# A graph layer's first stage rebuilt, and distances of edge targets made one pair ahead

### What is the reference?

```python
xn = layernorm(x)                               # x: 6250 x 512 float32
# graph attention over 100000 edges, sorted by dst
el = einsum((xn @ W_src + b_src), attn_l); er = einsum((xn @ W_dst + b_dst), attn_r)   # 8 heads
e = leaky(el[src] + er[dst]); a = softmax of e over the edges of each dst
gnn = segment_sum((xn @ W_val + b_val)[src] * a, dst)
# linear attention with random features, all rows
mix = (phi_q @ (phi_k.T @ V) / (phi_q @ sum(phi_k))) @ Wo
x = x + gnn + mix
# 8 experts of 512 x 512, sinkhorn gates, top 781 rows of each expert
x = x + ffn(layernorm(x))
```

### Which lines change?

From the seventh group on, the x loads of every other group are issued by ScalarE, each after it has copied the transposed tiles. The four rows for the logits go to one partition and TensorE spreads them over 128 by a product with ones; VectorE reads them in PSUM. The table of sources is loaded by GpSimd's queue, after its first lookups; targets, gate weights and chunk heads are loaded by SyncE's queue behind the first load of xT, and the fill of er_starts goes there too. VectorE's first batch of edge lookups comes after the second trip over x, not before the last. In the edge stage each loop step makes the distances of the pair after, then the one-hots of its own pair; distances have eight buffers instead of two. At a block's end the first distances of the next block are made, but its first one-hots only in that block's own code, after the sums were copied; the copy of xn2 moves behind the distances.

```diff
...
         s_prod = R2[:, 10496:12544].rearrange("p (k n) -> p k n", k=KC)
-        s_al = R2[:, 12544:13056]
-        s_ar = R2[:, 13056:13568]
-        s_bs = R2[:, 13568:14080]
-        s_bd = R2[:, 14080:14592]
+        s_rows = R2[0:1, 12544:14592].rearrange("p (r n) -> p r n", r=4)
...
         onehot = [wk(2112 + 128 * s, P) for s in range(2)]
-        absd = [wk(2368 + 128 * s, P) for s in range(2)]
+        absd = work[0:P, 2912:2912 + 8 * P].rearrange("p (s n) -> p s n", n=P)
         iota_f = wk(2624, P)
         one125 = wk(2750, 1)
-        zrow = wk(2752, D)
+        zrow = wk(2752, 160)
         thr = wk(3266, 1)
...
                 if g >= NXI:
+                    if g % 2:
+                        return
                     eng.wait_ge(S["xn_transposed"], g - NXI + 1)
...
                 eng.dma_start(w_q, Wq.rearrange(wv4, p=128)).then_inc(S["proj_params"], 16)
-                eng.dma_start(er_starts.rearrange("(p a r) h -> p a (r h)", p=P, a=16),
-                              blank.unsqueeze(1).to_broadcast([P, 16, 400])).then_inc(S["er_zeroed"], 16)
...
             load_xT(0, 0, None)
+            with nc.allow_non_contiguous_dma(reason="small"):
+                eng.dma_start(gw[:, :, :], gate_w.rearrange("o (k p) e -> p (o k) e", p=128)).then_inc(S["heads_in"], 16)
+                eng.dma_start(smi[0:NCH, 0, 0:1], dst.rearrange("(c r) -> c r", c=NCH)[:, 0:1]).then_inc(S["heads_in"], 16)
+                eng.dma_start(dst_i[:, :], dstT).then_inc(S["heads_in"], 16)
+                eng.dma_start(er_starts.rearrange("(p a r) h -> p a (r h)", p=P, a=16),
+                              blank.unsqueeze(1).to_broadcast([P, 16, 400])).then_inc(S["er_zeroed"], 16)
...
                 eng.wait_ge(val_written[j], 16 * G)
-            eng.wait_ge(S["er_started"], 16 * T)
-            eng.wait_ge(S["chunk_er"], 16)
+            eng.wait_ge(S["er_started"], 16 * T + 16)
             eng.dma_start(er_starts[0:NCH, :], sm[0:NCH, 0, :]).then_inc(S["ert_loaded"], 16)
...
+            eng.dma_start(src_i[:, :], srcT).then_inc(S["idx_loaded"], 16)
             eng.wait_ge(S["row_ready"], 2)
             eng.wait_ge(S["el_written"], 16 * G)
-            eng.wait_ge(S["idx_loaded"], 32)
+            eng.wait_ge(S["idx_loaded"], 16)
...
-            eng.wait_ge(S["heads_in"], 32)
+            eng.wait_ge(S["heads_in"], 64)
             eng.indirect_dma_start(out=sm[0:NCH, 0, :], out_offset=None, in_=er_tab[:, :],
-                                   in_offset=bass.IndirectOffsetOnAxis(ap=smi[0:NCH, 0, 0:1], axis=0)).then_inc(S["chunk_er"], 16)
+                                   in_offset=bass.IndirectOffsetOnAxis(ap=smi[0:NCH, 0, 0:1], axis=0)).then_inc(S["er_started"], 16)
             eng.wait_ge(S["er_zeroed"], 16)
...
+            pe.wait_ge(S["elr_params"], 96)
+            pe.wait_ge(S["row_ready"], 1)
+            for r in range(4):
+                last = mm(ps[:, 4 + r, :], ones[0:1, :], s_rows[:, r, :])
+            last.then_inc(S["rows_spread"], 1)
...
             pe.wait_ge(S["weights_kept"], NB)
+            pe.wait_ge(S["heads_in"], 64)
             zb16 = zrow.bitcast(BF16)
...
             act.dma_start(s_wsrc, W_src.rearrange(wv4, p=128)).then_inc(S["elr_params"], 16)
             act.dma_start(s_wdst, W_dst.rearrange(wv4, p=128)).then_inc(S["elr_params"], 16)
-            for d_, a_ in ((s_al, attn_l.rearrange("h f -> (h f)")), (s_ar, attn_r.rearrange("h f -> (h f)")),
-                           (s_bs, b_src), (s_bd, b_dst)):
-                act.dma_start(d_, a_.partition_broadcast(128)).then_inc(S["elr_params"], 16)
-            act.dma_start(src_i[:, :], srcT).then_inc(S["idx_loaded"], 16)
-            act.dma_start(dst_i[:, :], dstT).then_inc(S["idx_loaded"], 16)
-            with nc.allow_non_contiguous_dma(reason="small"):
-                act.dma_start(gw[:, :, :], gate_w.rearrange("o (k p) e -> p (o k) e", p=128)).then_inc(S["omega_params"], 16)
-                act.dma_start(smi[0:NCH, 0, 0:1], dst.rearrange("(c r) -> c r", c=NCH)[:, 0:1]).then_inc(S["heads_in"], 16)
+            for r, a_ in enumerate((attn_l.rearrange("h f -> (h f)"), attn_r.rearrange("h f -> (h f)"), b_src, b_dst)):
+                act.dma_start(s_rows[:, r, :], a_.rearrange("(a n) -> a n", a=1)).then_inc(S["elr_params"], 16)
             act.wait_ge(S["consts_ready"], 2)
...
                    two(2 * s).rearrange("p b (q n) -> p b q n", q=2), ACT.Copy).then_inc(S["xnT_ready"], 1)
+            def load_x(g, b):
+                act.dma_start(x_in[b][0:P, :, :], by_tile(x)[:, bass.ds(2 * g, 2), :]).then_inc(x_loaded[b], 16)
             def copy_lt(g, s):
...
                     .then_inc(S["elr_ready"], 1)
-            def trip(i):
+            def trip(i, more=True):
                 for b in range(NXI):
                     g = NXI * i + b
                     copy_xT(g, b % 2)
+                    if more and b % 2:
+                        load_x(g + NXI, b)
                     if not isinstance(g, int) or g >= 1:
                         copy_lt(g - 1, (b - 1) % 2)
...
             trip(0)
-            with act.Fori(1, G // NXI) as i:
+            with act.Fori(1, G // NXI - 1) as i:
                 trip(i)
+            trip(G // NXI - 1, False)
             copy_xT(G - 1, 0)
...
             act.wait_ge(S["hi_ready"], 1)
+            def distances(u, c):
+                for s in range(2):
+                    d_ = absd[:, bass.ds(2 * ((u + c) % 4) + s, 1), :].rearrange("p a n -> p (a n)")
+                    fn(d_, iota_f[0:P, :], ACT.Abs, bias=negdst[:, bass.ds(2 * u + s, 1)]).then_inc(S["act_step"], 1)
             def onehots(u, c):
                 for s in range(2):
                     k2 = 2 * (u + c) + s
-                    fn(absd[s][0:P, :], iota_f[0:P, :], ACT.Abs, bias=negdst[:, bass.ds(2 * u + s, 1)]).then_inc(S["act_step"], 1)
+                    d_ = absd[:, bass.ds(2 * ((u + c) % 4) + s, 1), :].rearrange("p a n -> p (a n)")
                     act.wait_ge(S["act_step"], k2 + c + 1)
                     act.wait_ge(S["onehot_free"], k2 + 1)
-                    fn(onehot[s][0:P, :], absd[s][0:P, :], ACT.Relu, scale=-1.0, bias=1.0).then_inc(S["onehot_ready"], 1)
+                    fn(onehot[s][0:P, :], d_, ACT.Relu, scale=-1.0, bias=1.0).then_inc(S["onehot_ready"], 1)
             def copy_xn2(t):
...
                     with act.Fori(lo, hi) as u:
-                        onehots(u + 1, c)
-                if not isinstance(c, int) or c >= 4:
-                    copy_xn2(c - 4)
+                        distances(u + 1, c)
+                        onehots(u, c)
+                onehots(hi, c)
                 fn(iota_f[0:P, :], iota_f[0:P, :], ACT.Identity, bias=one125[0:P, :]).then_inc(S["act_step"], 1)
                 act.wait_ge(S["act_step"], 2 * (hi + c) + 2 + c + 1)
                 if not isinstance(c, int) or c < T - 1:
-                    onehots(hi, c + 1)
+                    distances(hi, c + 1)
+                if not isinstance(c, int) or c >= 4:
+                    copy_xn2(c - 4)
             def copy_sums(c, hi):
...
-            onehots(0, 0)
+            distances(0, 0)
             def last_xn2(c):
...
                 v.wait_ge(S["elr_params"], 96)
+                v.wait_ge(S["rows_spread"], 1)
+                s_al, s_ar, s_bs, s_bd = [ps[:, 4 + r, :] for r in range(4)]
                 for w_, a_, o_ in ((s_wsrc, s_al, 0), (s_wdst, s_ar, H)):
                 for b_, a_, o_ in ((s_bs, s_al, 0), (s_bd, s_ar, H)):
-                    st.done(v.tensor_tensor(out=b_, in0=b_, in1=a_, op=ALU.mult))
-                    st.done(v.tensor_reduce(out=belr[:, o_:o_ + H], in_=b_[0:P, :].rearrange("p (h f) -> p h f", h=H), axis=AX.X, op=ALU.add))
+                    p_ = s_prod[0:P, 0, :]
+                    st.done(v.tensor_copy(p_, b_[0:P, :]))
+                    st.done(v.tensor_tensor(out=p_, in0=p_, in1=a_[0:P, :], op=ALU.mult))
+                    st.done(v.tensor_reduce(out=belr[:, o_:o_ + H], in_=p_.rearrange("p (h f) -> p h f", h=H), axis=AX.X, op=ALU.add))
...
             stats(0, 0, 0)
             trip(0)
-            st.n -= 3 * NXI
-            with v.Fori(1, G // NXI - 1) as i:
+            trip(1)
+            first_edge(0, HALF, S["looked_up_a"])
+            st.n -= 2 * 3 * NXI
+            with v.Fori(2, G // NXI) as i:
                 trip(i)
-            st.end(G // NXI - 1)
-            first_edge(0, HALF, S["looked_up_a"])
-            trip(G // NXI - 1)
+            st.end(G // NXI)
             norm(G - 1, 0)
             first_edge(HALF, T, S["looked_up_b"])
...
-            v.wait_ge(S["idx_loaded"], 32)
-            v.wait_ge(S["er_started"], 16 * T)
-            v.wait_ge(S["heads_in"], 32)
+            v.wait_ge(S["er_started"], 16 * T + 16)
+            v.wait_ge(S["heads_in"], 64)
             v.tensor_scalar(negdst[:, :], dst_i[:, :], -1.0, None, ALU.mult).then_inc(S["negdst_ready"], 1)
             def divide(g, b):
...
```

(4 more changed lines are left out.)

### Where does the old version spend its time?

One profiled execution on the slowest core, in us unless ns is written; L12 is line 12 of the kernel. 1 busy time (PEld: TensorE's weight loads), 2 busy tenths in 40 slices (PEclk: granted clock), 3 DMA queues, 4 the chain that ended last, 5 costly groups with the idle time before them and its releaser, 6 DMA issues.

```text
span 3234.4 us, 47573 instructions
## 1 busy us (share of the span) xinstructions
PE 2586.0 (80%) x10455; PEld 1772.5 (55%) x10456; DVE 1621.9 (50%) x2925; ACT 993.7 (31%) x2564; POOL 2235.5 (69%) x1846
## 2 busy tenths in 40 slices
PE   4749999999999978883588777778778788934998
PEld 2427776677667744442355555556556666723443
DVE  5702222222222248879854555565666666667332
ACT  1302222222222210002355444445545555600111
POOL 7187778777777777787787887777777777400454
PEclk9969999999999999995699999899989999955999
DMA  5242111111111133331566666777777777530111
GB/s 150 104 114 38 29 29 29 32 29 29 29 33 34 23 82 100 97 99 26 147 172 173 177 179 179 178 187 182 190 198 192 194 196 195 141 113 0 41 52 39
DMA packets 276650, 342.28 MB, mean 106 GB/s; under 512 B 164903, under 2 KB 184078, under 8 KB 276468
## 3 DMA queue, kind: packets, MB, share of 16 engines
q0 software_dynamic: 218592, 227.11, 31.3%
q1 hardware_dynamic: 52189, 97.76, 9.4%
q10 hardware_dynamic: 5812, 16.77, 1.6%
HBM read 286.69 MB, written 55.25 MB: 106 GB/s over the span
## 4 chain that ended last, share of the span: by engine, by line
PE 58%; DMA 13%; DVE 10%; issue 10%; POOL 4%; DVEq 2%; ACTq 1%; ACT 1%; another core or an unknown queue 0%; SPq 0%; POOLq 0%
PE ps L633 56%; DMA R<-val_tab,src_i 6%; POOL R L587 4%; DMA work<-in_x_dram 3%; DMA xm_tab<-work 2%; DVE work L1322 2%; DMA tb<-tb 1%; PE ps L920 1%; DVE work L1532 1%; DVEq L1438 1%; DVE R L1438 1%; ACT work L1096 0%; PE ps L878 0%; DVE R L1368 0%
## 5 line engine op out<-in xcount | busy, mean ns | idle before, releaser
L633 PE MATMUL ps<-R,work 125*125 (+3 forms) x5240 | 1679.8, 472 | 259.0 <-issue 84.7
L633 PEld LDWEIGHTS ps<-R,work 125*125 125x125 f32 (+2 forms) x5240 | 976.0, 195 | 868.3 <-issue 745.8
L545 POOL DMA_INDIRECT R<-el_tab,src_i x800 | 1007.4, 1259 | 338.7 <-issue 338.7
L587 POOL DMA_INDIRECT R<-val_tab,src_i x800 | 984.0, 1230 | 288.4 <-issue 186.8
L1438 DVE TENSOR_TENSOR R<-R,ps (+1 forms) x800 | 522.5, 693 | 155.5 <-DVE ps L1427 84.8
L1096 ACT ACTIVATE work<-work 125x125 f32<-125x125 f32 x900 | 277.8, 309 | 520.0 <-PE ps L633 367.2
L633 PE MATMUL ps<-work,R 128*128 128x250 f32 x1600 | 358.4, 382 | 49.8 <-DVE work L1262 49.8
L1093 ACT ACTIVATE work<-work,negdst 125x125 f32<-125x125 f32 x900 | 353.5, 393 | 60.5 <-issue 32.8
L633 PEld LDWEIGHTS ps<-work,R 128*128 128x128 f32 x1600 | 308.1, 194 | 86.7 <-issue 49.9
L1274 DVE TENSOR_TENSOR R<-ps,R 125x512 f32<-125x512 f32 x50 | 34.6, 692 | 353.8 <-PE ps L633 353.8
L611 POOL DMA_INDIRECT R<-out_dram,work x56 | 55.7, 995 | 219.4 <-DVEq L1605 202.7
(11 more groups left out here) (251 smaller groups left out, 2162.7 us busy)
## 6 DMA issues: line engine op xcount, KB each, us to landing
work<-in_x_dram SPq DMA_DIRECT2D x50, 500.0 KB
R<-el_tab,src_i POOLq DMA_INDIRECT x800
R<-val_tab,src_i POOLq DMA_INDIRECT x800
val_tab<-R SPq DMA_DIRECT2D x50, 253.9 KB
work<-R SPq DMA_DIRECT2D x25, 500.0 KB
xm_tab<-work ACTq DMA_DIRECT2D x25, 500.0 KB
work<-xm_tab SPq DMA_DIRECT2D x50, 250.0 KB
out_dram<-R SPq DMA_DIRECT2D x50, 250.0 KB
```

Source lines behind the costliest of these rows:

```text
L545: eng.indirect_dma_start(out=ELP[:, g, c, :], out_offset=None, in_=el_tab[:, :], in_offset=bass.IndirectOffsetOnAxis(ap=src_i[:, t:t + 1], ...
L587: eng.indirect_dma_start(out=ring[:, slot, :], out_offset=None, in_=val_tab[:, :], in_offset=bass.IndirectOffsetOnAxis(ap=src_i[:, 2 * u + ...
L633: return pe.matmul(o, l, r, start=start, stop=stop)
```

### How fast was the old version?

| what | value |
|---|---|
| median of 3 runs | 3232.83 us (3226.15 to 3237.4) |
| profiled execution, its time | 3236.21 us |
| its span | 3234.4 us |
| PE / DVE / ACT / POOL busy | 2586.0 / 1621.9 / 993.7 / 2235.5 us |
| granted TensorE clock, mean | 0.918 |
| first statistics of a group of x complete | 21.1 us |
| fill of er_starts by SyncE's queue | 3125.0 KB |
| bytes moved from 160 to 208 us | 185 GB/s |
| GpSimd's gathers: value rows, x800 | 984.0 us busy, 288.4 us idle before them; one every 1.51 us |

### Did it help?

Run time went up by 2.1%.

The changed kernel takes 3298.92 us (median of 8 runs, 3294.24 to 3307.36) against 3230.07 us for the kernel before beside it: ratio 1.0212, 95% interval 1.0197 to 1.0228. It is slower by 69 us; a gain of 35 us was forecast.

What follows compares the result with a forecast made beforehand. It took ScalarE's queue, then SyncE's x loads, to bound the first stage, and GpSimd to issue an edge-stage gather every 1.51 us. Sum: 3233 - 38 + 3, about 3198 us, range 3165 to 3232 us.

Steps and rivals of the forecast that it cites:

- The edge stage costs 3 us net: Edge stage: shorter chains inside blocks against first one-hots made after the previous block's sums were copied; +3 us net.
- The weighing of the boundary: Edge stage, between blocks: late first one-hots can cost up to 2 us in each of 33 later, short blocks.
- The rival for the other side: TensorE idles 2 us at all 50 boundaries, first stage gains only 25 us: about 3250 us; slower had chance 0.08.
- The gain of the first stage: Before the projections: 17 + 9 + 17 = 43 us gained, less some 5 us for copies the projections meet.
- the issues taken off ScalarE: First stage: ScalarE starts about 17 us earlier, no longer held by its queue's issues until 38.59 us.
- the second queue for x: First stage: half the later x loads leave SyncE's queue; 19 groups at 3.6 for 4.07 us give 9 us.
- Moving the fill of er_starts: First stage: the 3125 KB fill moves behind the first xT load, which it delayed; 17 us gained.
- most of it should reach the end: After the first stage: everything later, GpSimd's gathers included, starts from there, so most of the gain reaches the end.

### Why was the prediction wrong?

**"The edge stage costs 3 us net" is the step that failed, and the main cause of the outcome.** The edge stage took 1319.0 us instead of 1245.7. From the last product of one block to the first of the next TensorE spends 3.47 us instead of 1.96, 49 times, 73.9 us more; inside the blocks it spends 1149.1 against 1149.7 us. The order of ScalarE's work does it. It used to make the first two one-hots of a block before it copied the sums of the last, and the first was ready 0.26 us after the last product of the block before. Now it copies the sums (0.60 and 0.17 us), takes a square root (0.29 us), goes through the branches and makes two distances (0.69 us), and then makes the one-hots, while TensorE waits: the first is ready 3.22 us after that last product. With ScalarE's edge stage put back alone the kernel took 3293.8 us, 1.0045 of the kernel before, where the whole change took 1.0426 on a chip of the same kind; the new edge stage put alone into the kernel before took 1.0388.

**Which edit of the edge stage.** With only the first one-hots made early again the changed kernel fell from 1.0426 to 1.0219 and its boundaries from 171 to 125 us. With only the first one-hots late, but straight behind the copies, the old edge stage rose by just 1.1% (1.0045 to 1.0154) and its boundaries from 102 to 113 us. So a good part of the delay is that they stand in the next block's code, behind its branches and distances; distances and one-hots in turn instead of two and two took 23 us off the boundaries.

The late copy of xn2 is a second wait, hidden behind the first. Of the 73.9 us, 39.4 come before TensorE clears its banks, where it waits for that copy, and 34.5 between the clearing and the first product, where it waits for the one-hot. With the copy alone moved back the clearing came 0.85 us earlier (1.46 against 2.31 us after the last product), but the one-hot did not, and the kernel gained next to nothing (1.0395 against 1.0426, 168.2 against 171.0 us at the boundaries). With the one-hots early and the copy late, the copy made what was left at the boundaries, 2.56 against 2.08 us each. Only with both as before did the boundaries come down to 2.08 us.

**The weighing of the boundary was wrong.** The prediction named this very delay, priced it at up to 2 us for the 33 short blocks, and then set nearly all of it off against shorter chains inside a block. Those did not get shorter. The old order already made each distance while TensorE was busy. The new one made it worse: where ScalarE stood waiting for a buffer, its one-hot started a median of 0.04 us after TensorE freed it before, and 0.16 us after, and TensorE's idle time inside the blocks that ended with a one-hot rose from 123 to 166 us. That the inside came out equal is a balance, since TensorE, now late, hardly waits for VectorE's rows any more (11.9 against 74.8 us between 1600 and 2750 us). With the first one-hots early the kernel was still 1.7% slower than with the old edge stage (1.0219 against 1.0045), with 20.5 us more inside the blocks.

The prediction also set beside the delay that GpSimd, at one gather in 1.51 us, waits for TensorE only 47.4 us. With the delay those waits went from 55.4 to 152.4 us over the whole stage. The long blocks pay too, 1.81 to 3.33 us at the first 17 boundaries. The rival for the other side, TensorE idle for the late one-hots for 2 us at all 50 boundaries and 25 us gained in the first stage, had the right mechanism, but its own terms add up to 3233 + 100 - 25 = 3308 us and not to the 3250 us given with it. With the measured 74 us and 12 us it gives 3233 + 74 - 12 = 3295 us.

**The gain of the first stage came out right only as a sum.** The projections were to start 43 us earlier, less 5 us for copies that they meet, and start 36.8 us earlier (171.09 against 207.92 us). But the issues taken off ScalarE and the second queue for x, priced at 17 + 9 us, gave 9 us: the first gather of logits, which waits for the last el, starts at 151.8 instead of 160.7 us. ScalarE was free 18.5 us earlier, but the folding of the weights began only 11.1 us earlier (33.99 against 45.06 us), as it waits for the four rows. The groups then came every 3.11 us instead of 4.07, closer than the 3.6 us counted on, but single loads of x were waited for 22.83 and 14.61 us.

Moving the fill of er_starts, priced at 17 us, gave 28: from the first weight load of the projections to their first product went 49 us before (158.7 to 207.9) and 21 us after (149.8 to 171.1). It was not the first load of xT that counted, as the prediction had it. TensorE was released by VectorE, and VectorE had stood 43.11 us for a one-column transfer of row starts, issued behind the fill at 167.17 us and landed at 205.79; it now goes on at 169.37 us.

**And it did not arrive.** That "most of it should reach the end" failed: the edge stage starts only 12.4 us earlier. The earlier projections took TensorE out of the chain that ended last and left GpSimd's gathers of logits in it: of that chain between 210 and 1480 us, 74% was one line of TensorE's matmuls before and 72.5% the gathers after. The gathers start when the last el is stored, 9 us earlier (151.8 against 160.7 us), at one in 1.51 us, and the last starts at 1525.7 us against 1522.8; TensorE, early, waited 30.6 us for it. The prediction said that the gathers start from the first stage as well, and never priced them on their own: 800 gathers of logits and 50 scatters at 1.51 us are 1284 of the 1362 us in between.

**What stays open.** On the chips where the kernel before takes 3281 us the changed kernel is 4.3% slower, not 2.1%, with the same boundaries (171 us) but 53 us more inside the blocks than with the old edge stage (1279.4 against 1226.6). TensorE's granted clock was at its lower level for 258 us of the edge stage with the old order and 390 us with the new, against 131 and 164 us on the first chip. Whether that is cause or consequence wasn't tested.

What in the new order costs time inside the blocks wasn't separated either. Making distances and one-hots in turn did not take it back (1273.7 against 1268.6 us inside). All kernels with the distances a pair ahead also address their eight buffers from a register, and no run has the one without the other.

On the same chips the new first stage lengthens the edge stage: with the new edge stage in both, the inside of the blocks took 1243.0 us with the old first stage and 1279.4 with the new (1268.6 with the copy of xn2 early), one trace each. That is more than the 15 us by which the edge stage starts earlier, and fits that the new first stage with the old edge stage is no faster than the kernel before there. Why it does so is not known.

The branches have a part that the traces show without naming it. At a long boundary (2660.85 us) ScalarE sat idle for 3.23 us and TensorE for 2.56 us, with no releaser; before, such a stop fell behind the first pair (TensorE idle 3.36 us at 2612.98 us) and so overlapped it in part. The Trainium skill, in "Runtime: NRT & Kernel Launch", section "Instruction fetch mechanics", says that a taken branch whose target isn't in the two pages at hand stops the engine until the page is fetched. The idle times fit that, but no run here separates fetching from the rest of the branch's cost.

### What carries over to other kernels?

Where an accumulation runs in blocks, look first at what the consumer needs for the first item of the next block, and keep that ahead of the block's closing work (copies, statistics, branches): 1.5 us at each of 49 boundaries was 74 us here. When an edit put back alone gains nothing, look whether a second wait ends later and hides it. Making an intermediate earlier gains nothing when the step behind it was not waiting for it, and it can cost. And before a head start is booked to the end, follow every engine that starts from it: the one that binds the next thousand microseconds is the one whose start counts.

### What did the runs show of the hardware?

The same program took 3230 us on some chips and 3281 us on others, and a change of 2.1% there was one of 4.3% here; ratios from one kind of chip can't be mixed with those from another. Single loads of x, 500 KB each, were waited for up to 22.83 us when two queues carried them, and 16.39 and 13.95 us with one; no run changed the queue alone. Moving the buffers of an ACTIVATE to an address from a register put a register operation between its wait and itself: the one-hots that ScalarE was waiting to make start a median of 0.16 us after TensorE frees their buffer in every kernel with such addresses (0.16 to 0.19), and 0.04 us in every kernel without. In the traces of the changed kernel such operations on ScalarE's sequencer number 3731 in the edge stage with 336 us in all, against 1912 with 139 us before.
